# Sparse expert mixture between two attention layers: token slots get DRAM of their own, routing steps move earlier, VectorE takes the last batch's maxima, one copy of the relative scores

## The diff under test

The slots become a DRAM tensor of their own, cleared by DMA from a zeroed tile; the relative scores keep one DRAM copy instead of two (mask rows written once, and a group's rows are written only after the batch before has been read). VectorE subtracts the maxima of the last batch's groups 1 to 3. Routing steps are placed earlier; the first 4 scatters follow group (6, 3), the other 12 follow (7, 0). The tile buffer `xt` lives from the start, so the first four tile loads are issued during the attention; Wd is loaded after them. For the second half of the tokens, the normalization, choice and places come about one step earlier.

```diff
-            def mask_rows(p, groups):
+            def mask_rows(g):
-                for g in groups:
-                    for t in range(IT):
-                        sp.dma_start(
-                            rel[p][t, HH * g:HH * g + HH, :, S:PITCH].rearrange("h i l -> i h l"),
-                            mask[:].unsqueeze(1).to_broadcast([P, HH, P])).then_inc(mask_rows_out[p], 16)
+                sp.dma_start(
+                    rel[HH * g:HH * g + HH, :, S:PITCH].rearrange("h (t i) l -> i (h t) l", i=P),
+                    mask[:].unsqueeze(1).to_broadcast([P, HH * IT, P])).then_inc(mask_rows_out, 16)
...
-            def rows_out(b, p, g):
+            def rows_out(b, g):
+                after(sp, tr_in[g], 16 * IT * b)
...
                 scores_ahead(b + 1, 1 - p)
+                if b < 4:
+                    next(ahead["sync"])
             next(ahead["sync"])
...
-            SHARED = ((0, 3), (3, 0), (5, 0), (7, 0), (7, 1), (7, 2), (7, 3))
+            SHARED = ((0, 3), (3, 0), (5, 0), (6, 3), (7, 0))
...
                 for g in range(G):
-                    less_max(b, g)
+                    if b < B - 1 or g == 0:
+                        less_max(b, g)
...
+            def less_max(b, g):
+                u = 4 * b + g
+                dve.wait_ge(tm_ready, 2 * u)
+                after(dve, tt_full, 3 * (u - 1))
+                for t in range(IT):
+                    c = slice(0, P) if t == 0 else slice(P, P + S)
+                    dve.wait_ge(t_ready, 3 * u + 1 + 2 * t)
+                    nc.vector.tensor_tensor(
+                        Tm[:, g % 2, :, c], T[:, g % 2, :, c],
+                        rowmax[:, g % 2, t, :].unsqueeze(2).to_broadcast([P, HH, P * (t + 1)]),
+                        ALU.subtract).then_inc(tm_ready, 1)
...
-            SHARED = {(3, 0): 1, (4, 0): 1, (4, 2): 1, (5, 0): 1, (6, 0): 1, (6, 2): 1,
-                      (7, 0): 1, (7, 1): 2, (7, 3): 1}
-            FINAL = {(3, 0): 2, (5, 0): 4, (7, 1): 6}
+            SHARED = {(2, 3): 1, (4, 0): 1, (4, 2): 1, (4, 3): 1, (5, 3): 1, (6, 1): 1, (6, 2): 1,
+                      (6, 3): 2, (7, 3): 1}
+            FINAL = {(2, 3): 2, (4, 3): 4, (6, 3): 6}
...
                 scores(b, p, 1)
+                if not more:
+                    less_max(b, 1)
...
-    slots = bass.AP(tensor=rel[0].tensor, offset=0, ap=[[D, S * H * RUNS], [1, D]])
+    slots = nc.dram_tensor("m0_slots", [PARTS * TILES * P, D], F32).ap()
...
+    xt = sb("xt", [P, LOADS, 2, D])
-        xt = sb("xt", [P, LOADS, 2, D], F32, late)
...
+    CLEARED = -(-TILES // 4)
     def sync_program(sp):
+        def clear(h, tile):
+            n = min(CLEARED, TILES - tile)
+            sp.dma_start(rows_of(slots, TILES * h + tile, n), zeros[:].unsqueeze(1).to_broadcast([P, n, D])
+                         ).then_inc(cleared[h], 16)
...
+        sp.wait_ge(zeros_set, 1)
+        for tile in range(0, TILES, CLEARED):
+            clear(0, tile)
+            yield
         sp.dma_start(W[:], d["m0_Wgu"]).then_inc(w_in, 16)
-        yield
-        sp.dma_start(Wd[:].rearrange("k (e f) -> k e f", f=ROW)[:, :, 0:2 * D], d["m0_Wd"]).then_inc(wd_in, 16)
+        for tile in range(0, TILES, CLEARED):
+            clear(1, tile)
...
         for s in range(LOADS):
             load(s)
+        yield
+        sp.dma_start(Wd[:].rearrange("k (e f) -> k e f", f=ROW)[:, :, 0:2 * D], d["m0_Wd"]).then_inc(wd_in, 16)
...
         def scatter(h, ks):
-            if h:
-                pool.wait_ge(scattered, 16 * 2 * PART * h)
-            else:
-                for g in range(G):
-                    pool.wait_ge(*programs["relative_read"][g])
-            pool.wait_ge(index_ready, h + 1)
+            after(pool, scattered, 16 * 2 * PART * h)
+            if ks[0] == 0:
+                pool.wait_ge(cleared[h], 16 * -(-TILES // CLEARED))
+                pool.wait_ge(index_ready, h + 1)
...
-        scatter(0, range(0, 2))
+        scatter(0, range(EARLY))
         yield
         inverse_deviation(2)
-        for k in range(2, PART, 2):
-            scatter(0, range(k, k + 2))
-            yield
+        scatter(0, range(EARLY, PART))
+        yield
...
         for s in range(N):
             hidden(s)
-            if s == 2:
+            if s == 1:
                 choose(3)
             if s == 3:
+                places(1)
+            if s == 4:
                 shares(3)
-            if s == 4:
-                places(1)
                 owners(1)
...
         input_turned(1)
+        normalize(3)
         for s in range(N):
             tanhs(s)
-            if s == 0:
-                normalize(3)
...
-    rel = [nc.dram_tensor(f"relative_scores{p}", [IT, H, P, PITCH], F32).ap() for p in range(2)]
+    rel = nc.dram_tensor("relative_scores", [H, S, PITCH], F32).ap()
...
-        steps = dict(combine=(15, 17, 20, 22), sync=(8, 23), vector=range(15, 23), scalar=range(17, 24),
+        steps = dict(combine=(16, 18, 20, 22), sync=(8, 23), vector=range(16, 24), scalar=range(17, 24),
                      tensor=range(17, 24))
```

More of the change, by code:

```diff
@@ L134, in relative_attention @@
         er_high = sem("er_high")
-        mask_rows_out = [sem("mask_rows_out0"), sem("mask_rows_out1")]
+        mask_rows_out = sem("mask_rows_out")
         bn_raw, bn_mean, var_ready = sem("bn_raw"), sem("bn_mean"), sem("var_ready")
@@ L154, in bank_of @@
             return ring[fill % 2]
-        ahead["relative_read"] = [(tr_in[g], 16 * IT * (B - 1)) for g in range(G)]
         block = ctx.enter_context(nc.Block())
@@ L197, in rows_out, with rows_in @@
                     sp.dma_start(
-                        rel[p][IT - 1 - t, HH * g:HH * g + HH, :, l0:S].rearrange("h i l -> i h l"),
+                        rel[HH * g:HH * g + HH, P * t:P * t + P, l0:S].rearrange("h i l -> i h l"),
                         qe[:, n, :, l0:S]).then_inc(qe_out[n], 16)
-            def rows_in(b, p, g):
+            def rows_in(b, g):
                 for t in range(IT):
                     sp.wait_ge(qe_out[(2 * g + t) % 4], 16 * (2 * b + g // 2 + 1))
-                sp.wait_ge(mask_rows_out[p], 16 * IT * (G // 2 if b == 1 and g < G // 2 else G))
+                sp.wait_ge(mask_rows_out, 16 * G)
                 after(sp, t_ready, 12 * (b - 1) + 3 * g + 3)
@@ L209, in rows_in @@
                     i0 = P * t
[L210 removed]
+                    at = rel[HH * g, i0:i0 + 1, S - 1 - i0:S]
                     src = bass.AP(tensor=at.tensor, offset=at.offset,
[L212 removed]
+                                  ap=[[PITCH - 1, P], [S * PITCH, HH], [1, P * (t + 1)]])
                     dst = tr[:, g, :, 0:P] if t == 0 else tr[:, g, :, P:P + S]
@@ L216, in scores_ahead @@
             def scores_ahead(b, p):
-                rows_out(b, p, 0)
-                rows_out(b, p, 1)
-                rows_in(b, p, 0)
+                rows_out(b, 0)
+                rows_out(b, 1)
+                rows_in(b, 0)
                 keys(b, p)
[L221 to L227, removed]
+                rows_out(b, 2)
+                rows_in(b, 1)
+                rows_out(b, 3)
+                rows_in(b, 2)
+                rows_in(b, 3)
             sp.wait_ge(mask_set, 1)
-            mask_rows(0, range(G))
+            for g in range(G):
+                mask_rows(g)
             sp.dma_start(X_tiles[:, IT:], x_tiles[:, IT:]).then_inc(x_in[1], 16)
-            mask_rows(1, range(G // 2))
             scores_ahead(0, 0)
@@ L411, in _ @@
                     statistics(b + 2, p)
+                if not more:
+                    less_max(b, 1)
                 routing(b, 1)
                 scores(b, p, 2)
+                if not more:
+                    less_max(b, 2)
                 if begun:
@@ L419, in _ @@
                 scores(b, p, 3)
+                if not more:
+                    less_max(b, 3)
                 routing(b, 3)
             output(B - 1, 1)
+            next(ahead["vector"])
         @block.scalar
@@ L519, in _ @@
                 exps(b, 0, third)
-                if b in (3, 5):
+                if b in (3, 5, 6, 7):
                     next(ahead["scalar"])
@@ L523, in _ @@
                     relative(b + 1, 1, two)
-                    if b in (3, 5):
+                    if b in (3, 5, 6):
                         next(ahead["scalar"])
@@ L531, in _ @@
                 exps(b, 1, two)
-                if b in (4, 6):
+                if b == 4:
                     next(ahead["scalar"])
@@ L536, in _ @@
                 exps(b, 1, third)
+                if b in (3, 5, 7):
+                    next(ahead["scalar"])
                 if more:
-                    if b in (3, 5, 6):
-                        next(ahead["scalar"])
                     relative(b + 1, 3, two)
                 exps(b, 2, two)
+                if not more:
+                    next(ahead["scalar"])
                 if more:
@@ L550, in _ @@
                     chunk(b + 2, 1)
-            next(ahead["scalar"])
```

(54 more changed lines are left out.)

23 lines of the change are left out of this document (5 added, 18 removed).

## The program it belongs to

```python
# layer 0: x = x + attention(layernorm(x), ctx); x = x + mixture(layernorm(x))
QEr = jnp.einsum('bhsd,ld->bhsl', q, Er_s)
Srel = _skew(QEr)                                  # row i shifted by i
attn = (jnp.einsum('bhsd,bhtd->bhst', q, k) + Srel) / math.sqrt(dh)
attn = jax.nn.softmax(jnp.where(causal, attn, -jnp.inf), axis=-1)
out = jnp.einsum('bhst,bhtd->bhsd', attn, v)
...
w, idx = jax.lax.top_k(xf @ Wr, 2)                 # 2 of 8 experts per token
w = jax.nn.softmax(w, axis=-1)
y_e = (silu(xf @ W1[e]) * (xf @ W3[e])) @ W2[e]     # 128 -> 192 -> 128
out = sum over the two chosen e of w_e * y_e
# layer 1: another attention (no relative scores) and another mixture (16 experts)
```

## Baseline

| | |
|---|---|
| Time, median of 3 runs | 659.55 us (655.57 to 660.13) |
| Profiled execution: time, span | 663.53 us, 661.7 us |
| TensorE matmul busy | 550.3 us (83%) |
| VectorE busy | 421.7 us (64%) |
| ScalarE busy | 386.3 us (58%) |
| GpSimd busy | 270.3 us (41%) |
| DMA moved | 84.54 MB, mean 128 GB/s |
| Mean granted TensorE clock | 0.936 of full |

### Profiler output for the unedited kernel

One profiled execution on the slowest core, in us unless ns is written; L12 is line 12 of the kernel. 1 busy time (PEld: TensorE's weight loads), 2 busy tenths in 40 slices (PEclk: granted clock), 3 DMA queues, 4 the chain that ended last, 5 costly groups with the idle time before them and its releaser, 6 DMA issues. The chain is left out here.

```text
span 661.7 us, 11825 instructions
## 1 busy us (share of the span) xinstructions
PE 550.3 (83%) x3456; PEld 383.1 (58%) x3456; DVE 421.7 (64%) x1472; ACT 386.3 (58%) x828; POOL 270.3 (41%) x254
## 2 busy tenths in 40 slices
PE   2788789788798756595889799999999997999997
PEld 1355466565565544374667566656665664676764
DVE  5376566658757831373255478888888764788764
ACT  1657477767766413353447367877787763554552
POOL 6145345545535585126067350321102130554543
PEclk9789899999999876698889799999999998999999
DMA  9799989697797920424332221122121101000000
GB/s 280 233 338 307 278 260 305 210 315 229 248 293 221 313 79 28 104 78 136 100 96 69 68 73 29 28 49 49 33 89 33 33 1 36 2 1 16 17 9 24
DMA packets 105262, 84.54 MB, mean 128 GB/s; under 512 B 7504, under 2 KB 100944, under 8 KB 105072
## 3 DMA queue, kind: packets, MB, share of 16 engines
q1 hardware_dynamic: 102000, 78.99, 40.2%
q0 software_dynamic: 2192, 4.72, 2.2%
q10 hardware_dynamic: 1008, 0.08, 0.1%
HBM read 39.86 MB, written 35.52 MB: 114 GB/s over the span
## 5 line engine op out<-in xcount | busy, mean ns | idle before, releaser
L275 POOL TENSOR_TENSOR a_Tm<-a_T,a_rowmax 128x512 f32<-128x512 f32 x64 | 93.7, 1468 | 96.9 <-DVE a_rowmax L348 94.6
L1557 DVE TENSOR_REDUCE a_nmax<-bank 128x2 f32<-128x512 f32 x128 | 87.2, 694 | 21.2 <-PE bank L1782 20.3
L1679 ACT ACTIVATE a_PT<-bank 128x512 f32<-128x512 f32 x128 | 74.0, 608 | 37.3 <-PE bank L1799 37.2
L348 DVE CUSTOM_DVE_ANT_0 a_T<-bank,a_tr 128x128 f32<-128x128 f32 (+1 forms) x256 | 75.4, 352 | 26.6 <-PE bank L622 26.4
L476 ACT COPY a_qe<-bank 128x512 f32<-128x512 f32 x96 | 54.8, 596 | 32.2 <-PE bank L611 26.6
L484 ACT ACTIVATE a_PT<-bank 128x512 f32<-128x512 f32 x96 | 55.1, 610 | 26.6 <-PE bank L631 25.8
L631 PE MATMUL bank<-identity,a_Tm 128*128 128x128 f32 x384 | 57.1, 286 | 14.2 <-POOL a_Tm L275 10.5
L2463 PE MATMUL bank<-m_s_xparts,m_s_parts 128*128 128x512 f32 x216 | 67.7, 449 | 1.0 <-PEq L1948 0.9
L1799 PE MATMUL bank<-a_qm,a_kmask 128*128 128x256 f32 x256 | 62.6, 327 | 1.7 <-DVE a_qm L1566 1.1
L2145 POOL TENSOR_TENSOR m_s_hid<-m_s_scaled,m_s_bcS 128x512 f32<-128x512 f32 x32 | 41.2, 1290 | 49.7 <-DVE m_s_scaled L2283 43.2
L631 PEld LDWEIGHTS bank<-identity,a_Tm 128*128 128x128 f32 x384 | 47.0, 147 | 24.9 <-POOL a_Tm L275 16.1
(11 more groups left out here) (217 smaller groups left out, 1146.3 us busy)
## 6 DMA issues: line engine op xcount, KB each, us to landing
relative_scores<-a_qe SPq DMA_DIRECT2D x32, 512.0 KB, 5.0
a_tr<-relative_scores SPq DMA_DIRECT2D x32, 512.0 KB, 5.9
relative_scores<-a_qe SPq DMA_DIRECT2D x32, 256.0 KB, 4.4
a_tr<-relative_scores SPq DMA_DIRECT2D x32, 256.0 KB, 4.3
a_kmask<-a_kst SPq DMA_DIRECT2D x64, 128.0 KB, 4.0
relative_scores<-a_mask SPq DMA_DIRECT2D x16, 256.0 KB, 5.2
m_s_xt<-relative_scores SPq DMA_DIRECT2D x22, 128.0 KB, 2.6
m_slots_out<-m_s_ys SPq DMA_DIRECT2D x22, 128.0 KB
```

The costliest lines, as they stand in the source:

```text
L275: nc.gpsimd.tensor_tensor(Tm[:, g % 2, :, c], T[:, g % 2, :, c], rowmax[:, g % 2, t, :].unsqueeze(2).to_broadcast([P, HH, P * (t + 1)]), A ...
L348: ins = nc.vector.tensor_tensor_reduce(out=T[:, g % 2, hh, c], in0=src[:, k * n:k * n + n], in1=tr[:, g, hh, c], scale=1.0, scalar=LOWEST, ...
L1557: nc.vector.tensor_reduce(nmax[:, g % 2, f // 2, c:c + QUAD + 1:QUAD], score_bank(u, f)[:].rearrange("p (h j) -> p h j", j=S), AX.X, ALU.m ...
L1679: nc.scalar.activation(PT[:, g % 2, f].rearrange("p j i -> p (j i)"), stb[f % 2][:], ACT.Exp, scale=SCALE).then_inc(pt_ready, 1)
```

## A guess before measuring

The prediction placed the gain in TensorE's waits at the seam between first attention and mixture, with the attention's DMA engines 0.89 busy. It summed 10 + 5 + 5 - 3 = 17 us less, giving 642 us, range 634 to 651.

## Measured

Faster: a run takes 2.9% less time than it did.

The change made the kernel faster: 638.79 us median (637.61 to 640.10, 4 runs) against 658.62 us (655.57 to 660.13, 4 runs) for the kernel before on the same chip. The ratio is 0.9705, 95% interval 0.9663 to 0.9747, so 19.8 us less by the medians.

The account below looks back on a forecast made before the run.

Parts of the forecast that it names:

- The last batch: First attention's last batch: subtractions on VectorE take GpSimd's scatters off the path TensorE's transposes wait for; 10 us less.
- The tile loads: Between the attention's last addition and the first tile: loads issued ahead hide the 7.3 us wait; 5 of 7 us off.
- the reserve of 2 us: Tile loads: only 5 of 7 us taken off, in case the scatters after group (7, 0) end later than the attention.
- The second half's tokens: Mixture, second half's scatter and first tile, where TensorE idles 9.1 us: places a step earlier return 5 us.
- Against this stand about 3 us: Attention: four scatters before GpSimd's (7, 0) subtraction and 1.5 MB of clears, about paid for by 2 MB fewer mask rows.
- The way to the other side: DMA-bound attention: clears, single copy's wait, earlier routing lengthen batches by 3 us each; 667 us; slower by over 1%: 0.03.

## Afterwards

### Why the prediction was right, and where its sum was not

The time, 638.8 us, lies in the forecast range and 3 us from the forecast 642. The main mechanism was named and sized well. Two terms of some 7 us each were missing, a gain at the start and a loss at the mixture's end; that they nearly cancel, and the sum still came out, is luck.

- **The last batch.** The prediction took off 10 us because GpSimd's scatters would no longer stand between its subtractions of the row maxima and TensorE's transposes. This is the main cause of the gain: with the subtractions put back on GpSimd, and the scatters between them, the kernel took 651.3 us, 1.8% of the time before or 11.7 us more than the changed kernel, and TensorE's transposes again waited 11.0 us for GpSimd, where they wait 1.2 us in all in the changed kernel. In that run's trace the attention ended 11.3 us later, and 7.3 us were left at the end. VectorE needs 1.8 us for a group; 2.5 had been estimated. The Trainium skill, "GPSIMD Engine Reference", section 4.1 Engine selection, calls GpSimd about twice as slow as VectorE for elementwise work with two inputs; here it is 2.9 us against 1.8, so 1.6 times. The prediction counted the wait and not the clock that goes with it: from the output of the batch before the last to that of the last, TensorE was busy for 14.2 us at a granted clock of 0.70 before, 11.1 at 0.81 with the subtractions put back, and 8.3 at 1.00 in the changed kernel. No run parts the two.
- **The tile loads.** Taken off: 5 of 7 us, since loads issued ahead would hide the wait. From the attention's last addition to the first tile it takes 3.3 us instead of 7.8, so the size was right. With the loads alone put back into the mixture's block, behind the load of the weights Wd, the first tile came 5.4 us later and the kernel took 642.7 us, some 3.6 us more by the ratios, though not clear of the measurement's spread. The way was another than forecast. The scatters end with the attention, as the reserve of 2 us had it, so the loads go out 0.5 us after its last addition has ended, and before it was 1.0 us. What changed more is their place: they now stand ahead of the 768 KB of Wd, and the first tile follows 2.4 us after their issue, where it took 6.3 us behind them. The run moved place and time together, so the place is argued from the traces and not shown by itself.
- **The second half's tokens.** Taken off: 5 us. From the first tile to the second half's first tile the trace has 42.3 us instead of 45.5, so 3.2; the second half's scatter of 16 transfers still takes 20 us on GpSimd, and TensorE still waits 6.6 us for the first tile behind it. This term was too large. It was undone only together with four other parts, none of which moves this stretch in a run of its own (41.6 to 42.3 us); there it became 44.1 us, so about 1.8 us come from the order. Of the other 1.4, 0.4 us is the tokens' index, for which VectorE now needs one instruction instead of three ahead of the scatter (so the places' index is more than renamed); 1.0 us stays open.
- **"Against this stand about 3 us."** This is the step that failed. It holds four scatters ahead of a subtraction, and clears of the slots, which the mask rows that are written once were to pay for byte by byte; the start had no term of its own. In fact the start gains: batch 0's output comes 7.6 us earlier. One cause is a wait which the prediction passed over. The wait puts GpSimd's two clears of the key tile (7 us) behind VectorE's first work; before, they ran together, and two normalizations took 7.03 us instead of 0.60. With the clears alone put back early the kernel took 643.1 us, and the last product of the mixture came 5.3 us later. The other is the mask: with a second set of mask rows alone written again, batch 0's output came 4.9 us and the last product 4.2 us later (642.2 us), since four of the writes keep SyncE's queue for about 4 us ahead of a batch's score rows, and their landing is waited for 2.2 us more. The weighing by bytes had missed that such writes stand in line in front of transfers that are waited for. What the four scatters and the clears cost by themselves no run shows.
- **What was lost again.** The prediction had no loss behind the second half's first tile. The additions of gathered rows and VectorE's steps for the next attention moved one mixture step later (16 instead of 15), GpSimd's gathers behind them too, and at the mixture's end VectorE waits 5.1 us for rows and TensorE 6.5 us for VectorE. With only these steps put back the kernel took 632.9 us, ratio 0.9594 of the time before against 0.9705: about 7 us of the gain are given back here.
- **The way to the other side** (a DMA-bound attention whose batches become 3 us longer) did not come about: from batch 0's output to batch 5's the kernel before takes 132.2 us and the changed one 131.7, with the DMA engines' share in this stretch up from 0.84 to 0.90.

With five parts undone together (both parts of the start, the subtractions, the loads, the second half's order) the kernel took 668.4 us, 1.0133 of the time before: they hold the whole gain, and the rest of the change, slots of their own with clears, one copy, earlier routing and later steps, costs about 9 us by the ratio. The later steps, by their own run, make 7 of them. The trace with the five parts undone is only 2.7 us longer than that of the kernel before, all of it behind the last tile, where these steps lie. How the rest divides, and why five parts together are worth 4.3% where the four undone singly add up to 3.1%, stays open.

### What to carry to other kernels

When an engine issues slow work (here 16 scatters at 1.27 us each) between the pieces that another engine waits for, moving the short pieces to an engine with idle time can pay, as it did here; moving the slow work instead was not tried. Read the start of a trace as carefully as its seams: a clear of 7 us beside the first short instructions, and 4 us of writes that could be left out ahead of score rows, each moved the first output by 5 us. When a load ahead is meant to hide a wait, look at what stands before it in the queue as well as at when it is issued. And when work upstream gets faster, look at what was scheduled by step numbers downstream: moving it later "to fit" gave back 7 us of some 27.

### What the hardware showed that was not expected

GpSimd's clears held VectorE up for their whole length: the first of two normalizations, an instruction of 0.34 us elsewhere, lasted 6.97 us, until both clears of 3.5 us had ended. The Trainium skill, "SBUF — State Buffer", section Who interferes with whom, says that VectorE and GpSimd share one pair of ports under an exclusive lock, which VectorE needs in its two-port modes, or with two inputs from SBUF beside a GpSimd instruction that reads SBUF. The traces agree: the clears and the normalization end together, within 0.2 us, and with the clears later the pair of normalizations takes 0.60 us. It happens once more in the changed kernel, at 322 us: a normalization for the next attention lasts 3.72 us beside a clear of 3.54, where the longest of these took 0.92 us before. What that costs no run shows.

The same shows in the two runs that put GpSimd's subtractions back into the last batch. Timeline of the run with five parts undone: an addition of two SBUF tiles, 0.42 us elsewhere, takes as long as the two subtractions beside it.

```profile
245.11 2.90 POOL L287 TENSOR_TENSOR a_Tm<-a_T,a_rowmax 128x512 f32<-128x512 f32 x2
...
245.37 2.93 DVE L391 TENSOR_TENSOR X<-X,a_att 128x256 f32<-128x256 f32 x1
```
